# Loading one expert's first weights ahead of the expert boundary in a dense-routed FFN

## What was changed

Four edits. The load of W1 moves from fourth to first place of the five transfers of a boundary. Its wait is taken after mm1(3), the last reader of W1, instead of after mm1(2). The bias matmul of mm2 takes the routing row from partition 0 of WB (the same values) instead of from WROW, and so WROW's next load waits for the last broadcast of WROW instead of for the end of the expert.

```diff
@@ emit_mm2
-                        rhs = (WROW[0:1, tt * 512:(tt + 1) * 512] if e_i > 0
+                        rhs = (WB[0:1, tt * 512:(tt + 1) * 512] if e_i > 0
                                else ONES[0:1, 0:512])
@@ the loop over experts
                     if e_i > 0:
+                        gq_w1.append(P.emit("gpsimd",
+                                lambda e, e_i=e_i: e.dma_start(out=W1[:], in_=w1cat[e_i]),
+                                waits=[w1_free], inc="GQ", inc_n=16))
                         gq_wrow = P.emit("gpsimd",
...
-                        gq_w1.append(P.emit("gpsimd",
-                                lambda e, e_i=e_i: e.dma_start(out=W1[:], in_=w1cat[e_i]),
-                                waits=[w1_free], inc="GQ", inc_n=16))
                         gq_w2.append(P.emit("gpsimd",
                                 lambda e, e_i=e_i: e.dma_start(out=W2[:], in_=w2cat[e_i]),
                                 waits=[w2_free], inc="GQ", inc_n=16))
...
                             pm1_free[r] = ("SV", wb_evac)
+                        wrow_free = ("ST", tb_)
                         wb_ready = ("SV", wb_evac)
...
                     h1_ready[2] = emit_mm1(e_i, 2, wb_ready, mm1_first_w)
-                    w1_free = ("ST", C["ST"])
                     h1g_free[1] = emit_mm2(e_i, 1, h1_ready[1])
                     h1_ready[3] = emit_mm1(e_i, 3, wb_ready, mm1_first_w)
+                    w1_free = ("ST", C["ST"])
                     h1g_free[0] = emit_mm2(e_i, 2, h1_ready[2])
                     h1g_free[1] = emit_mm2(e_i, 3, h1_ready[3])
 
                     w2_free = h1g_free[1]
-                    wrow_free = h1g_free[1]
                     wb_free = ("SV", state["xadd"])
```

## The computation

```python
def _L0_ffn_ref(hidden, router_w, router_b, sw1, sb1, sw2, sb2, rw1, rb1, rw2, rb2):
    ...
    weights = jnp.zeros_like(router_probs).at[jnp.arange(T)[:, None], topk_idx].add(topk_probs)
    sh = jax.nn.gelu(flat @ sw1 + sb1, approximate=False)
    shared_out = (sh @ sw2 + sb2) / N_SHARED
    h1 = jax.nn.gelu(jnp.einsum('td,edh->teh', flat, rw1) + rb1[None], approximate=False)
    expert_out = jnp.einsum('teh,ehd->ted', h1, rw2) + rb2[None]
    mixed = jnp.einsum('ted,te->td', expert_out, weights)
    return (shared_out + mixed).reshape(b, s, d)
...
x = x + _L0_attn_ref(_layernorm(x, axis=-1), ...)
x = x + _L0_ffn_ref(_layernorm(x, axis=-1), ...)
```

## Baseline

| | |
|---|---|
| time, median of 3 runs | 4486.12 us (4478.59 to 4845.45) |
| profiled execution: its time / span of its slowest core | 4527.57 / 4525.9 us |
| spans of the 8 cores | 4453.8 to 4525.9 us |
| TensorE busy | 3082.8 us, 68% of the span |
| L729 (mm1) and L817 (mm2) matmuls, busy | 1055.0 and 1033.4 us |
| TensorE idle before L868 (broadcast of WROW) | 459.2 us, of which 434.9 us until the DMA into W2 |
| DMA W<-w1cat, W<-w2cat: median from issue to landing | 29.2, 51.6 us |
| DMA B1C<-b1col (8 KB): the same | 3.3 us |

### Profiler output for the unedited kernel

The page is one execution under the profiler, slowest core; times in us unless marked ns, Lnnn a source line. Parts: engine busy times, 40 slices in busy tenths (PEclk is TensorE's granted clock), DMA queues, the critical chain, the costliest instruction groups (busy, mean ns, idle before and its releaser), DMA issues.

```text
span 4525.9 us, 45454 instructions; the slowest of 8 cores (4453.8 to 4525.9 us)
## 1 busy us (share of the span) xinstructions
PE 3082.8 (68%) x15473; PEld 1358.6 (30%) x15668; DVE 963.6 (21%) x2098; ACT 856.6 (19%) x1354; POOL 28.7 (1%) x55
## 2 busy tenths in 40 slices
PE   1454454544545474794994968949959689599597
PEld 0222222222222231341442423414324234144243
DVE  5122222222222226101211211212111112121111
ACT  0222332223223210210201101102011011021110
POOL 0000000000000000000000000000000000000000
PEclk7555555555555577897997988979969889799798
DMA  2100000000000004004004031040040210400401
GB/s 79 25 1 1 1 1 1 1 1 1 1 1 1 1 1 75 1 1 75 1 1 75 1 51 25 1 75 1 5 70 1 47 29 1 75 1 1 75 1 75
DMA packets 7082, 98.76 MB, mean 22 GB/s; under 512 B 1860, under 2 KB 2260, under 8 KB 2260
## 3 DMA queue, kind: packets, MB, share of 16 engines
q0 software_dynamic: 3984, 77.79, 10.1%
q1 hardware_dynamic: 2884, 18.06, 1.1%
HBM read 165.10 MB, written 8.39 MB: 38 GB/s over the span
## 4 chain that ended last, share of the span: by engine, by line
PE 64%; DVE 11%; another core or an unknown queue 7%; issue 7%; ACT 6%; DMA 3%; DVEq 1%; ACTq 0%; POOL 0%; SPq 0%; POOLq 0%
PE PM L729 23%; PE PM L817 22%; PE PS L424 5%; DVE SMASK L404 4%; ACT PT L409 4%; PE PS L385 3%; ACT PT L395 3%; DMA W<-w2cat 2%; PE PM L827 2%; DVE AVN L441 2%; PE PTR L448 2%; PE PS L330 1%; PE PS L491 1%; DVE RZ L436 1%
## 5 line engine op out<-in xcount | busy, mean ns | idle before, releaser
L729 PE MATMUL PM<-XLN,W 128*128 128x512 bf16 x4509 | 1055.0, 396 | 9.2 <-issue 2.7
L817 PE MATMUL PM<-H1G,W 128*128 128x512 bf16 x4518 | 1033.4, 380 | 9.5 <-issue 7.2
L746 ACT ACTIVATE H1G<-PM,B1C 128x512 bf16<-128x512 f32 x576 | 396.2, 688 | 2193.1 <-PE PM L729 2193.0
L729 PEld LDWEIGHTS PM<-XLN,W 128*128 128x128 bf16 x4608 | 463.7, 101 | 595.3 <-issue 184.5
L817 PEld LDWEIGHTS PM<-H1G,W 128*128 128x128 bf16 x4608 | 429.7, 98 | 543.0 <-issue 65.2
L424 PE MATMUL PS<-VA,PT 128*128 128x65 bf16 x2560 | 176.6, 243 | 349.9 <-ACT PT L409 349.9
L834 DVE TENSOR_TENSOR XRES<-XRES,PM 128x512 f32<-128x512 f32 x288 | 198.2, 688 | 1016.2 <-PE PM L827 1016.2
L795 DVE TENSOR_TENSOR H1G<-H1G,WB 128x512 bf16<-128x512 bf16 x512 | 217.8, 425 | 746.0 <-ACT H1G L746 746.0
L385 PE MATMUL PS<-QT,KT 64*128 64x512 bf16 x640 | 322.3, 600 | 73.1 <-ACT PT L395 72.5
L868 PE MATMUL PM<-WROW,ONES 1*128 1x512 bf16 x32 | 18.6, 580 | 459.2 <-DMA W<-w2cat 434.9
L395 ACT ACTIVATE PT<-PS 128x512 bf16<-128x512 f32 x384 | 209.0, 595 | 566.4 <-PE PS L385 565.8
(11 more groups left out here) (99 smaller groups left out, 1061.5 us busy)
## 6 DMA issues: line engine op xcount, KB each, us to landing
W<-w1cat POOLq DMA_DIRECT2D x9, 4096.0 KB, 29.2
W<-w2cat POOLq DMA_DIRECT2D x9, 4096.0 KB, 51.6
XRES<-xt SPq DMA_DIRECT2D x8, 1024.0 KB
ot<-XRES SPq DMA_DIRECT2D x8, 1024.0 KB
WRF<-wr_rl POOLq DMA_DIRECT2D x1, 2048.0 KB, 17.1
MASKS<-c_masks SPq DMA_DIRECT2D x1, 1024.0 KB
B1C<-b1col POOLq DMA_DIRECT2D x9, 8.0 KB, 3.3
B2S<-b2row POOLq DMA_DIRECT2D x9, 2.0 KB, 3.2
```

The costliest lines, as they stand in the source:

```text
L729: lambda e, psv=psv, kc=kc, ht=ht, tt=tt: e.matmul(psv, W1[:, kc * DFF + ht * 128: kc * DFF + (ht + 1) * 128], xln(kc)[:, tt * 512:(tt + 1 ...
L746: lambda e, h1sl=h1sl, psv=psv, e_i=e_i, ht=ht: e.activation(h1sl, psv, AF.Gelu, bias=B1C[:, (e_i % 2) * 16 + ht: (e_i % 2) * 16 + ht + 1]),
L817: lambda e, psv=psv, kc=kc, dtl=dtl, buf=buf: e.matmul(psv, W2[:, kc * D + dtl * 128: kc * D + (dtl + 1) * 128], H1G[:, buf * 8192 + kc * 512:
```

## Expected

Where the change acts, TensorE was taken to be either working without a pause or waiting for weights. The sum was 4486 - 220 + 20 = 4286 us; the forecast was 4285 us, range 4250 to 4340 us.

## On the chip

Run time went down by 4.8%.

The changed kernel takes 4271.6 us, the median of 10 runs (lowest 4268.15), against 4486.46 us before (10 runs, lowest 4478.59). The ratio is 0.9521 with a 95% interval of 0.9495 to 0.9546: 214.9 us less by the medians, 204 to 227 us by the interval. Some executions have half or all of the cores at a lower granted clock; the ratios leave these out, and of the profile of the first experiment, which is one of them, only DMA times and waits for DMAs are compared with the others.

The account below looks back on a forecast made before the run.

Parts of the forecast that it names:

- W2 alone takes 26 us: At an expert boundary, W2's load without W1 ahead: 52.5 - 29.4 = 23.1 us plus some 3 us, about 26 us.
- the gap falls to about 28: TensorE's idle time before the broadcast at a boundary falls from 55.6 to about 28 us.
- 3 us of start: At W2's load, some 3 us of start, a small transfer's time, no longer hidden behind W1.
- The wait isn't removed: At the boundary, the broadcast still waits for W2, which can't start earlier; the wait shrinks only by W1's share.
- 220 us gained: Over the eight boundaries, TensorE's shorter waits before the broadcast save 8 x 27.5 = 220 us.
- 20 us given back by the clock: In later experts, shorter rests may lower TensorE's granted clock more often: 4 us per expert, about 20 us together.
- The way to no gain: Granted clock 11% lower across all eight experts costs 8 x 27 = 216 us, leaving about 4480 us; within 2%: chance 0.03.

Follow-up runs that it names:

- the first experiment: Changed kernel, but W1's load, still first of its group in the queue, waits for the old expert's end; 4466.5 us, ratio 0.9955 to the kernel before.

## Review

### Why the prediction was right

The forecast was 4285 us in a range of 4250 to 4340; the kernel took 4271.6 us against 4486.46 before (ratio 0.9521, 0.9495 to 0.9546).

**The main cause.** Before, both 4 MB weight loads of the next expert ran while TensorE stood still at the boundary. W1 was issued together with W2, although its last reader, mm1(3), was done some 60 us earlier. The change starts W1's load there, under the last two mm2 passes, and only W2's is left in the gap. TensorE's wait at one boundary, read on the slowest core, fell from 55.6 to 29.0 us; over eight boundaries and averaged over the cores it fell from 425 to 214 us, which is 212 us of the 215 us gained. With W1 still first in the queue but started at the end of the expert the kernel took 4466.5 us; with W1's move as the only edit it took 4274.93 us. So the early start is the cause, and neither the order by itself nor the bias row's new source is. The load costs TensorE nothing where it now runs: the span less the wait is as long as before (table below).

**W2 alone takes 26 us, and the gap falls to about 28.** Right. The estimate was W2's landing time less W1's, 52.5 - 29.4 = 23.1 us, plus 3 us of start. W2 by itself lands in 26.9 us (median of its nine loads), and the gaps average 27 us over the cores. Subtracting the landing times gave the right size: one load alone lands in 26.9 us and the second of two in 52.5, nearly twice that. How the 26.9 us split into the 23.1 and the 3 of the estimate no run shows.

**W1 has to be ahead of the transfers that wait for the expert's end.** The prediction didn't say this, it took the new place in the queue as given; it is half of the change. With W1's new early wait but its old place behind b2, it was issued 0.49 us after b2, at the end of the expert, and the kernel took 4469.27 us. The queue is served in program order: a transfer that is free to go stands behind one that is not. The kernel before had taken W1's wait even earlier, after mm1(2), which was safe and worth nothing for the same reason.

**The wait isn't removed, since it counts every transfer put in the queue.** Right. With W2 counted on a semaphore of its own the wait at the boundary was 2.74 us on core 1, 3.3 us in the mean over cores and boundaries, and the time 4077.05 to 4124.47 us in three runs. About 23 us per boundary were still to be had after the change, and it is the counted wait that held them.

The Trainium skill, DMA: Bandwidth & Descriptors, section "Why a DMA increments its semaphore by 16 and not by 1", says that two DMAs in flight on one semaphore can fill each other's count, so that a wait for the first may pass before it has landed; it advises one semaphore per transfer in flight. No run here shows such early passing; it is the reason why W2 was given its own semaphore rather than a smaller count on the shared one.

**220 us gained, 20 us given back by the clock.** Both terms were too large, and they partly cancelled (200 us net, against 215 measured). The 220 us were 8 x (55.6 - 28), with the gap of one boundary of core 0, one of the longest; over all boundaries and cores the gap was 53.2 us before and 26.7 after, and the mean wait saved is 212 us. That the second was too large in the other direction, and so left the sum within 15 us of the measured time, is luck: the 20 us were not given back. They were estimated from a late window of core 0 with a granted clock of 0.94, and this was a trait of cores 0 and 1 in that execution from about 3150 us on, not of late experts. In a window of a late expert in which core 0 has 0.94 too, the windows view of the kernel before gives for core 5 (columns: window, length, busy us and count of PE, PEld, DVE, ACT and POOL, PEclk, DMA share, GB/s):

```profile
4050.00:4100.00 50.00, 50.00 (x228) 21.59 (x226) 10.94 (x22) 11.00 (x16) 0.00 (x0) 1.00 0.00 1
```

The cleanest evidence is the span less TensorE's wait for DMA at the boundaries, core by core in each kernel's profiled run (span from the cores view, wait from the waits view; span - wait, in us):

| core | before | changed | W2 on its own semaphore |
|---|---|---|---|
| 0 | 4525.9 - 434.9 = 4091.0 | 4253.1 - 211.7 = 4041.4 | 4122.5 - 22.7 = 4099.8 |
| 3 | 4453.8 - 412.9 = 4040.9 | 4241.0 - 202.3 = 4038.7 | 4073.4 - 33.9 = 4039.5 |
| 5 | 4458.3 - 416.9 = 4041.4 | 4262.9 - 218.2 = 4044.7 | 4072.9 - 32.9 = 4040.0 |
| 7 | 4468.9 - 427.0 = 4041.9 | 4261.5 - 222.5 = 4039.0 | 4072.5 - 33.8 = 4038.7 |

With rests of 53, 27 and 3 us (means over cores and boundaries) between experts the remainder of the program takes 4039 to 4045 us on cores 3, 5 and 7. On these cores shorter rests cost nothing in the clock. Cores 0 and 1 had some 48 us more in the profiled run of the kernel with the longest rests, none in that of the changed kernel and some 59 us in that of the kernel with the shortest; whether such stretches come more often with shorter rests, these few runs don't show.

**The way to no gain, a clock lower by 11% in all experts,** did not come about: on core 1 of the changed kernel the granted clock is 1.00 from 2200 to 2250 us and from 4100 to 4150 us, with 228 and 227 matmuls in 50 us.

### What to carry to other kernels

Look at each transfer in a wait at a stage boundary and ask which instruction was the last to read its buffer; a load can start there, but on a queue served in program order it must also stand ahead of every transfer whose own wait comes later. When a consumer's wait is for the count of a whole queue, it ends with the last of them to land, whether the consumer needs it or not: here that held some 23 of the 27 us that were left at each boundary. Before a term is read from one core's windows, check the cores view: the slowest core is the one on the page, and it may be the odd one.

### What the runs showed of the hardware that was not expected

Two cores of a die had a lower granted clock than the other two, for stretches. With W2 on a semaphore of its own, core 1 was at 0.81 from about 2100 to 2250 us and again from about 3110 to 3260 us, 185 to 196 matmuls in 50 us, while core 2 did 221 to 228; this left cores 0 and 1 some 59 us behind core 2's 4063.5. The profiled run of the kernel before had its cores 0 and 1 some 48 us longer than the others, once the boundary waits are taken off; there the clock dips from about 3150 us on, to 0.87 to 0.99 in windows of 50 us. What sets it off stays open. It doesn't follow the length of the rests in order, since the changed kernel, in the middle, had none of it in its profiled run, whose spans less waits are within 6 us of each other on all eight cores. Neighbouring cores dip together: with W1 first but started late, the profiled run has from 2250 to 2300 us a clock of 0.81 on cores 0, 1, 6 and 7 and of 1.00 on cores 2 to 5, and from 4250 to 4300 us 1.00 on cores 0, 1, 6 and 7 and 0.81 to 0.82 on cores 2 to 5.

The Trainium skill, TensorE: Matmul & The Clock Gate, section "Seeing it yourself", tells of a peak-current limiter that takes a whole die to 13/16 of the clock once three of its cores run dense matmuls. The 0.81 agrees with that ratio. The rest does not: in the profiled run of the changed kernel all eight cores ran the FFNs' matmuls at 1.00 in the windows of 50 us away from the boundaries, and where the lower clock came, it came by pairs of cores, at times with the other pair of the die at 1.00; the measurement decides.

A rest leaves its mark on the clock after it, and even a rest of 3 us with the four broadcasts does: the windows view of core 5, with W2 on its own semaphore, has around a boundary (columns as in the view of core 5 above)

```profile
2083.00:2086.00 3.00, 0.37 (x1) 0.09 (x1) 0.66 (x1) 0.00 (x0) 0.43 (x1) 0.90 1.05 175
2086.00:2089.00 3.00, 1.16 (x2) 0.20 (x2) 1.20 (x3) 0.00 (x0) 0.00 (x0) 0.50 1.07 175
2089.00:2092.00 3.00, 2.64 (x7) 0.83 (x8) 0.91 (x2) 0.00 (x0) 0.00 (x0) 0.50 1.03 175
2092.00:2095.00 3.00, 3.00 (x9) 1.04 (x8) 0.43 (x1) 0.69 (x1) 0.00 (x0) 0.50 1.09 175
2095.00:2100.00 5.00, 5.00 (x23) 2.23 (x22) 0.85 (x2) 1.44 (x3) 0.00 (x0) 0.94 0.85 131
```

The granted clock falls to 0.50 (1.2 GHz) during the broadcasts and is back (2.4 GHz) some 5 us after mm1's matmuls start at 2089.88 us. At the same boundary of the same core it is back some 3 us after mm1's start in the changed kernel (start 2119.67 us, 0.50 until 2122, 1.00 from 2124) and some 6 us after it in the kernel before (start 2138.16 us, 0.50 until 2144, 1.00 from there). So about the same small cost is paid after a rest of 53, 27 or 3 us, which fits that the remainder of the program has the same length in all three kernels.

A small transfer behind a large one in the same queue took as long as the large one: b1's 8 KB landed in 3.3 us before and in 26.1 us (median) once they stood behind W1, which itself took 26.2.
